# Gate and up projections of a fused FFN kernel: seven block products in place of eight, from the third chunk on

## The diff under test

Chunks 0 and 1 keep the old form (chunk 1 leaves its last two hidden tiles to be reduced later). From chunk 2 on, the stack of gate and up of one tile is read as a 2 x 2 block matrix, [[G1, G2], [U1, U2]] (two halves of the 512 features), times [[Y11, Y12], [Y21, Y22]] (halves of features by halves of tokens). Seven products of 128 x 256 by 256 x 256 are taken, each for the high and low part of its y operand: 28 matmuls of 256 columns. Of the seven weights three are blocks of gate and up, and four are sums, made once by GpSimd beside chunk 1, tested for exactness, kept in DRAM (`prep`) and streamed back in every chunk into the room of gate and up. Tiles go in six slots, five of two tiles and one of one.

```diff
+    FAST = 2
+    SLOTS = ((0, 1), (2, 3), (4, 5), (6,), (7, 8), (9, 10))
+    PROD = 7
...
+    FFN_SLOT, MIX_SLOT = 4, 4
+    P0_BANK, SPARE_BANK, SUM_BANK, UP_BANK = 0, 1, 2, 3
...
+        prep = nc.dram_tensor("prep", (P, TILES, PROD, W), F32).ap()
...
+            def load_part(s, first):
+                tiles, p = SLOTS[s], 4 * (s % 2) + (not first)
+                xs = slice(0, FIRST_PART) if first else slice(FIRST_PART, PROD)
...
+                             prep[:, tiles[0]:tiles[-1] + 1, xs, :].rearrange("p j x t -> p j (x t)")
+                             ).then_inc((first_part_in if first else rest_in)[s % 2], 16)
+
+            def reload(c, s, first):
+
+                sp.wait_ge(seven_done, seven(c, s, FIRST_PART if first else PROD))
+                load_part((s + 2) % len(SLOTS), first)
...
+            def product(c, s, x, psum, exact, first, last):
+
+                for j in range(len(SLOTS[s])):
+                    for k in range(2):
+                        for part in range(2):
+                            w, y = fast_weight(s, x, j, k), fast_y(x, part)[:, k * W:(k + 1) * W]
+                            mm = pe.matmul(psum[:, j * W:(j + 1) * W], w if exact else w.bitcast(F32),
+                                           y if exact else y.bitcast(F32),
+                                           start=first and j == 0 and k == 0 and part == 0,
+                                           stop=last and k == 1 and part == 1, skip_group_check=True)
+                mm.then_inc(seven_done, 1)
+
+            def slot(c, s, exact, fill, last=False):
...
+                elif s == MIX_SLOT + 1 and not last:
+                    pe.wait_ge(y_sum_done, pieces(4, c + 1, 2))
+                    pe.wait_ge(y_kept, pieces(3, c + 1, 1))
...
+                product(c, s, 0, p0, exact, True, False)
...
+                product(c, s, 1, p_up, exact, True, False)
+                fill(0)
+                ready(2)
+                pe.wait_ge(part_kept, kept(c, s, 1))
+                product(c, s, 2, p_sum, exact, False, False)
+                product(c, s, 3, p0, exact, False, True)
+                fill(1)
+                ready(4)
+                pe.wait_ge(rest_in[s % 2], loads(c, s))
+                pe.wait_ge(part_kept, kept(c, s, 2))
+                product(c, s, 4, p_sum, exact, False, False)
+                fill(2)
+                ready(5)
+                pe.wait_ge(part_kept, kept(c, s, 3))
+                product(c, s, 5, p_sum, exact, False, True)
+                fill(3)
+                ready(6)
+                pe.wait_ge(hid_done, hids(c, s, 1))
+                product(c, s, 6, p_up, exact, False, True)
+                fill(4)
...
+                slot(c, 0, exact, downs(c - 1, SLOTS[5], True, (0, 2, 2, 2, 2)))
+                slot(c, 1, exact, downs(c, SLOTS[0], False, (0, 1, 3, 3, 1)))
...
+                slot(c, 2, exact, downs(c, SLOTS[1], False, (0, 1, 3, 3, 1)))
+                slot(c, 3, exact, downs(c, SLOTS[2], False, (0, 0, 2, 4, 2)))
+                slot(c, 4, exact, with_ffn(downs(c, SLOTS[3], False, (0, 0, 1, 1, 2))))
                 if not last:
...
+                    fast_mix(c + 1)
+                    late = downs(c, SLOTS[4], False, (2, 1, 2, 2, 1))
+                else:
+                    late = downs(c, SLOTS[4], False, (0, 0, 2, 2, 4))
+                slot(c, 5, exact, late, last)
+                if last:
+                    for m in range(KD):
+                        for i in SLOTS[5]:
+                            down_one(c, i, m, exact)
...
+            def keep_p0(c, s, last=False):
+
+                act.wait_ge(seven_done, seven(c, s, 1))
...
+                act.activation(bank[SUM_BANK][:, width(s)], bank[P0_BANK][:, width(s)], ACT.Copy).then_inc(part_kept, 1)
+
+            def keep_sum(c, s, half):
+
+                act.wait_ge(seven_done, seven(c, s, 3 if half == 0 else 5))
+                act.wait_ge(hid_done, hids(c, s, 0))
+                act.activation(parts[half][:, width(s)], bank[SUM_BANK][:, width(s)], ACT.Copy).then_inc(part_kept, 1)
...
+            def up_sum(c, s, half):
...
+                dve.tensor_tensor(parts[half][:, width(s)], bank[UP_BANK][:, width(s)], parts[half][:, width(s)], ALU.add
+                                  ).then_inc(hid_done, 1)
...
+            def sum_half(half):
...
+                pool.tensor_tensor(s1, u1, u2, ALU.add).then_inc(half_summed, 1)
+                pool.wait_ge(half_summed, done + 1)
+                pool.tensor_tensor(s2, s1, g1, ALU.subtract).then_inc(half_summed, 1)
+                pool.tensor_tensor(s3, g1, u1, ALU.subtract).then_inc(half_summed, 1)
+                pool.wait_ge(half_summed, done + 2)
+                pool.tensor_tensor(s4, g2, s2, ALU.subtract).then_inc(half_summed, 1)
```

More of the change, by code:

```diff
@@ L54, in adaln_ffn_kernel @@
     HALVES = (slice(0, TOK // 2), slice(TOK // 2, TOK))
+    W = TOK // 2
     LOW = HALF * RANK
@@ L185, in adaln_ffn_kernel @@
         stored = [sem(f"stored{m}") for m in range(KD)]
+        a_kept = sem("a_kept")
+        sums_kept = [sem(f"sums_kept{i}") for i in range(2)]
+        first_part_in = [sem(f"first_part_in{i}") for i in range(2)]
+        rest_in = [sem(f"rest_in{i}") for i in range(2)]
         mix_done = sem("mix_done")
+        seven_done = sem("seven_done")
+        part_kept = sem("part_kept")
+        y_kept = sem("y_kept")
+        y_sum_done = sem("y_sum_done")
+        fast_y_hi_done = sem("fast_y_hi_done")
+        fast_y_lo_done = sem("fast_y_lo_done")
+        half_summed = sem("half_summed")
+        half_tested = sem("half_tested")
+        all_tested = sem("all_tested")
+        flag_all_done = sem("flag_all_done")
+        max_step = sem("max_step")
         gate_done = sem("gate_done")
@@ new lines, in halves, with y_psum @@
+        def halves(ap):
+            return ap.rearrange("p (k t) -> p k t", k=2)
+        def y_psum(c_naive, kk, half):
+            first = (2 - 2 * kk) if c_naive else 2 * kk
+            return banks[:, first:first + 2, HALVES[half]]
+        y11s, y21s, y22s, y12_11 = (halves(h[:, n, :]) for n in range(4))
+        y22_12 = halves(w_stage[:, 3, :])
+        y_t2, y_t4 = y11s, y22_12
+        Y_OPERAND = (y11s, y22_12, y_t2, y21s, y12_11, y22s, y_t4)
+        Y_ORDER = (0, 1, 3, 2, 4, 5, 6)
@@ new lines, in adaln_ffn_kernel, with of_tile, width, seven @@
+        parts = [hid[:, n, :] for n in range(2)]
+        gates = [gated[:, n, :] for n in range(2)]
+        def of_tile(i):
+            for tiles in SLOTS:
+                if i in tiles:
+                    j = tiles.index(i)
+                    return gated[:, :, j * W:(j + 1) * W], (j if len(tiles) == 2 else LAG)
+        def width(s):
+            return slice(0, len(SLOTS[s]) * W)
+        def seven(c, s, e):
+            return c * (PROD * len(SLOTS)) + (PROD * (s - FAST * len(SLOTS)) + e)
@@ new lines, in kept, with silus, hids, loads @@
+        def kept(c, s, e):
+            return c * (3 * len(SLOTS)) + (3 * (s - FAST * len(SLOTS)) + e)
+        def silus(c, s, e):
+            return c * (2 * len(SLOTS)) + (FAST * TILES + 2 * (s - FAST * len(SLOTS)) + e)
+        def hids(c, s, e):
+            return c * (4 * len(SLOTS)) + (FAST * TILES + 4 * (s - FAST * len(SLOTS)) + e)
+        def loads(c, s):
+            each = len(SLOTS) // 2
+            return c * (16 * each) + 16 * (s // 2 + 1 - FAST * each)
+        def pieces(per, c, e):
+            return c * per + (e - FAST * per)
@@ L293, in adaln_ffn_kernel, with half_sums, at_end @@
+        def half_sums(half):
+            return (sums[:] if half % 2 else w_stage[:, 3, :]).rearrange("p (x t) -> p x t", t=P)
+        def at_end(c, i):
+            return c == FAST - 1 and i in SLOTS[-1]
         block = ctx.enter_context(nc.Block())
@@ L319, in keep_split, with load_own @@
                 sp.wait_ge(ab_kept, 3 * 16)
-            def load_own(c):
-                for j in range(NB):
+            def load_own(c, which=slice(0, NB)):
+                for j in range(which.start, which.stop):
                     w = sp.value_load(ad_i[0:1, bass.ds(c * NB + j, 1)], min_val=0, max_val=ADAPTERS - 1)
@@ new lines, in _, with fast @@
+            sp.wait_ge(up_done, TILES + 8)
+            for n in range(2):
+                sp.wait_ge(sums_kept[n], TILES * 16)
+            for s in range(2):
+                load_part(s, True)
+                load_part(s, False)
+            def fast(c, last):
+                more = (lambda s, first: None) if last else (lambda s, first: reload(c, s, first))
+                reload(c, 0, True)
+                if not last:
+                    sp.wait_ge(mix_done, (c + 1) * KD)
+                    load_mix(c + 1)
+                reload(c, 0, False)
+                reload(c, 1, True)
+                reload(c, 1, False)
+                sp.wait_ge(h_done, c * KD)
+                load_own(c, slice(0, HALF))
+                reload(c, 2, True)
```

(263 more changed lines are left out.)

305 lines of the change are left out of this document (267 added, 38 removed).

## The computation

```python
x = x + ffn0(cond0(x))      # cond0: y = w[condition]-mixed channels of each batch
x = x + ffn1(cond1(x))      # cond1: h = x W^T + low-rank adapter of the batch; ffn1: int8-like quantised h times ternary weight

def ffn0(y):                # INTER = 1408, HIDDEN = 512
    g = einsum('th,ih->ti', y, gate_w) * gate_s     # gate_w, up_w, down_w hold -1, 0, 1
    u = einsum('th,ih->ti', y, up_w) * up_s
    return einsum('ti,hi->th', silu(g) * u, down_w) * down_s

def ffn1(h):
    scale = max(max(abs(h), axis=-1), 1e-5) / 127
    return (clip(round(h / scale), -128, 127) * scale) @ ternary(weight).T + bias
```

## Where the time went without the edit

| what | value |
|---|---|
| median of 3 runs | 676.63 us (676.04 to 677.48) |
| profiled execution | 677.02 us, its span 675.2 us |
| TensorE busy | 663.3 us, 98% of the span |
| TensorE's share of the chain that ended last | 96% |
| VectorE busy | 372.9 us, 55% |
| ScalarE busy | 206.8 us, 31% |
| GpSimd busy | 21.1 us, 3% |
| DMA, mean rate over the span | 77 GB/s |

### One profiled run, no edit

One profiled execution on the slowest core, in us unless ns is written; L12 is line 12 of the kernel. 1 busy time (PEld: TensorE's weight loads), 2 busy tenths in 40 slices (PEclk: granted clock), 3 DMA queues, 4 the chain that ended last, 5 costly groups with the idle time before them and its releaser, 6 DMA issues.

```text
span 675.2 us, 9680 instructions
## 1 busy us (share of the span) xinstructions
PE 663.3 (98%) x3212; PEld 544.1 (81%) x3212; DVE 372.9 (55%) x484; ACT 206.8 (31%) x319; POOL 21.1 (3%) x35
## 2 busy tenths in 40 slices
PE   7999999999999999999999999999999999999996
PEld 4888888788887888878888788887888788887885
DVE  4887736826277261863628535375543845257366
ACT  4663332124221242213422124221332124322251
POOL 2100001000010000100001000000001000010000
PEclk9999999999999999999999999999999999999999
DMA  7785433422034120450105401153101430024202
GB/s 259 239 302 166 75 83 48 93 79 72 0 58 112 48 70 0 70 145 3 70 6 76 136 23 47 16 77 124 65 5 29 64 124 1 0 44 82 94 3 62
DMA packets 94412, 51.82 MB, mean 77 GB/s; under 512 B 75282, under 2 KB 78370, under 8 KB 94130
## 3 DMA queue, kind: packets, MB, share of 16 engines
q1 hardware_dynamic: 93826, 50.55, 29.1%
q10 hardware_dynamic: 464, 0.85, 0.4%
q0 software_dynamic: 96, 0.05, 0.1%
HBM read 41.73 MB, written 9.70 MB: 76 GB/s over the span
## 4 chain that ended last, share of the span: by engine, by line
PE 96%; DVE 1%; SPq 1%; issue 1%; DMA 0%; ACT 0%; POOL 0%; DVEq 0%
PE bank L462 47%; PE acc L462 24%; PE bank L511 4%; PE bank L512 4%; PE bank L513 4%; PE bank L428 4%; PE bank L551 4%; PE bank L523 2%; PE bank L543 1%; PE bank L542 1%; PE bank L691 1%; PE acc L691 0%; DVE y_lo L883 0%; SPq L285 0%; DMA mixw<-mix_w 0%
## 5 line engine op out<-in xcount | busy, mean ns | idle before, releaser
L462 PE MATMUL bank<-y_hi,ffn 128*128 128x512 f32 x696 | 272.5, 392 | 2.1 <-POOL flags L1159 1.3
L462 PE MATMUL bank<-y_lo,ffn 128*128 128x512 f32 x696 | 271.0, 389 | 0.0
L462 PEld LDWEIGHTS bank<-y_hi,ffn 128*128 128x128 f32 x696 | 130.7, 188 | 30.8 <-issue 3.4
L462 PEld LDWEIGHTS bank<-y_lo,ffn 128*128 128x128 f32 x696 | 130.7, 188 | 26.9
L462 PE MATMUL acc<-hid_hi,ffn 128*128 128x512 f32 x352 | 137.6, 391 | 0.0
L462 PE MATMUL acc<-hid_lo,ffn 128*128 128x512 f32 x352 | 137.0, 389 | 0.0
L892 DVE SCALAR_TENSOR_TENSOR hid<-bank,vecs,gated 128x512 f32<-128x512 f32 x88 | 65.1, 740 | 93.6 <-PE bank L462 93.6
L790 ACT ACTIVATE hid_hi<-hid 128x512 fp32r<-128x512 f32 x88 | 55.6, 632 | 182.9 <-DVE hid L892 161.9
L781 ACT ACTIVATE gated<-bank,vecs 128x512 f32<-128x512 f32 x88 | 60.5, 687 | 133.0 <-PE bank L462 133.0
L898 DVE TENSOR_TENSOR hid_lo<-hid,hid_hi 128x512 fp32r<-128x512 f32 x88 | 60.9, 692 | 66.8 <-ACT hid_hi L790 66.8
L462 PEld LDWEIGHTS acc<-hid_hi,ffn 128*128 128x128 f32 x352 | 66.1, 188 | 13.5
(11 more groups left out here) (139 smaller groups left out, 542.8 us busy)
## 6 DMA issues: line engine op xcount, KB each, us to landing
xc<-x_cols SPq DMA_DIRECT2D x32, 256.0 KB, 3.7
b_own<-b_split SPq DMA_DIRECT2D x128, 64.0 KB, 2.2
out<-xc SPq DMA_DIRECT2D x32, 256.0 KB, 2.1
xr<-x_rows SPq DMA_DIRECT2D x7, 1024.0 KB, 5.1
a_own<-a_split SPq DMA_DIRECT2D x64, 64.0 KB, 2.4
xc<-ffn_w SPq DMA_DIRECT2D x4, 768.0 KB, 5.1
w_stage<-ffn_w SPq DMA_DIRECT2D x3, 768.0 KB, 5.6
h<-ffn_w SPq DMA_DIRECT2D x3, 768.0 KB, 6.0
```

Source lines behind the costliest of these rows:

```text
L462: mm = pe.matmul(psum, lhs[k][exact], part if exact else part.bitcast(F32), start=first and k == 0 and part is hi[k], stop=last and k == n ...
```

## Measured

Change in run time: +8.6%.

The kernel after takes 734.5 us (731.78 to 737.33, 4 runs) against 676.45 before: the ratio is 1.0856, 95% interval 1.0813 to 1.0899. It is 58 us slower, far outside the forecast range. The profiled execution took 731.78 us, its span is 729.9 us (675.2 before).

The account below looks back on a forecast made before the run. The prediction took TensorE to bound the kernel: 676.6 us, less 18.7 of matmul time, plus 13.5 of new waits (7.5, 3 and 3), gives 671.4. It forecast 671 us, range 659 to 685.

Parts of the forecast that it names:

- TensorE bounds the kernel and any new wait counts in full: Middle chunk: TensorE busy for all 81.00 us without removable waits, so only less matmul time helps; new waits count fully.
- The streamed weights "should arrive in time", at no cost: Weights streamed in each chunk while few transfers run (60 GB/s) should arrive in time; no time was added for them.
- GpSimd's sums "lie beside the second chunk", at no cost: GpSimd's making of the weight sums was placed beside the second chunk; no time was added for it.
- A tile saves 0.28 us, a chunk 3.1, six chunks 18.7: Gate and up: 28 matmuls of 256 columns replace 16 of 512, 3.34 us a tile against 3.62; 18.7 us saved.
- The wait after the mix, 1.5 us five times: Last slot's first product waits for two block copies and one subtraction, about 1.5 us beyond the mix, five times: 7.5.
- The one-tile slot, 0.5 us six times: Products of 0.48 us there are shorter than a copy: about 0.5 us each, six times, 3 us added.
- Entry to the third chunk and the end of the last, 3 us: Operands and hidden values are built there with little behind them: 3 us added.
- The strongest way to slower (0.8 us in each of 36 slots, 690 us): Slots wait for copies or sums queued behind ScalarE or VectorE work: 29 us, not 10.5; slower by over 0.2% had 0.32.

## Looking back

### Why the prediction was wrong

The kernel became 58 us slower (734.5 us against 676.45), where 671 us was forecast. The main cause is that TensorE, which had been busy for 98% of the span, now waits: its waits sum to 57.2 us, against 7.5 before. The change put weights, sums and operands into the in-order queues of the other four engines, and these delivered late. What single changes to the kernel took away shows it:

- Issuing the streamed weights ahead of the adapter's loads gave 19.7 us (one run).
- Pacing the copy of the unsummed blocks into DRAM over the second chunk gave 6 us (one run). Both together gave 25.6 us.
- Leaving the sums out of the second chunk on top of these, with a copy of gate and up in their place, gave another 11.6 us (the result is then not the reference's).
- Covering the handoff after the mix with down products gave another 6.4 us.

With all four the kernel took 690.9 us, still 14.4 above before. The steps of the forecast, one by one (a late chunk is one of the fifth to seventh):

- **TensorE bounds the kernel and any new wait counts in full.** Right: busy time hardly changed (663.3 to 667.6 us) while the span grew by 54.7 us.
- **The streamed weights "should arrive in time", at no cost.** This step failed. The transfer rate was there, but the room was free about 12 us before the transfer went out, because the one issuing queue was busy with twelve adapter loads for 11 us. TensorE waited six times for these weights, 15.6 us in all, two of them followed by some 3 us at half clock; with the order of issue changed all six waits are gone.
- **GpSimd's sums "lie beside the second chunk", at no cost.** This step failed worst: that chunk grew from 82.3 to 101.4 us. The sums' arithmetic is short (0.46 us a piece), but GpSimd waited 18.9 us for stores of earlier sums to land, ScalarE's silu stood 43.9 us behind stores that waited for GpSimd, and VectorE's tests of the sums stood ahead of its hidden values. Without sums, and with the copy paced, the chunk took 80.4 us.
- **A tile saves 0.28 us, a chunk 3.1, six chunks 18.7.** Too large. With transfers in time, gate and up of a late chunk took 38.4 us without their one wait, against 40.12 before: 1.8 us saved. Most of the matmuls of 256 columns followed one another at the 0.12 us that was forecast, but about 1.5 us went into short stops. The 88 down matmuls, cut into groups between them, lost 0.74 us (20.06 to 20.80), which was not in the forecast. Even with the handoff covered a late chunk gains almost nothing: 81.36 us against 81.72.
- **The wait after the mix, 1.5 us five times.** Right: 1.49 us, five times, 7.4 us in all.
- **The one-tile slot, 0.5 us six times.** Near: 0.75 us, six times, 4.5 us.
- **Entry to the third chunk and the end of the last, 3 us.** Too small. The named waits are 3.0 and 1.3 us, and a further 3.7 us at the start of the fourth chunk, whose cause the profile does not name.
- **The clock.** Not in the forecast. In seven stretches behind waits TensorE worked 24.5 us at 1.2 GHz, about 12 us of extra time (an estimate from windows); after the 3.7 us wait at the fourth chunk's start sixteen block matmuls took 3.46 us, where the same sixteen at 2.4 GHz in a late chunk took 2.07. This is why busy time did not fall although fewer columns were computed.
- **The strongest way to slower (0.8 us in each of 36 slots, 690 us).** Not what happened: of the handoffs between products only the two above (1.49 and 0.75 us) are named waits in the slots. Most of the waiting lay on queues that the sum had called free.

Left open: why TensorE stands for 3.7 to 5.4 us at the fourth chunk's start ("issue" in the profile); it did so in every kernel with block products. The place is always the same: TensorE's program loops over the third to seventh chunk, and the wait stands where the first pass ends and the program jumps back. The later passes show no such wait, and the kernel before has one of 0.6 us at the same place of its own loop. From 270 to 274.5 us, around this wait, the DMA view of the kernel after has two packets of instructions (packets, MB, share of 16 engines):

```profile
q8 instruction: 2, 0.03, 2.9%
```

That TensorE waits there for its own instructions was not tried. How much of the 14.4 us it and the half clock behind it make was not tried either. With all four edits it took 5.4 us; the other large named wait is one of 9.4 us for the first streamed weights, behind copies that in part only stand in for the sums.

### What to carry to other kernels

When a kernel is bound by one engine at 98%, cost a change by the queues that will feed it: for each new transfer ask which issuing queue it stands in, what stands ahead of it, and for how long (twelve small loads held it for 11 us here). Work called free "beside" another stage is free only if no engine on the path has to pass it in its own queue: a store that waits for another engine's sum, placed ahead of a silu, makes that sum part of the critical path. And a saving of an eighth of the columns can vanish in what comes between the matmuls: of 3.1 us forecast per chunk 1.8 were found, and the down matmuls cut into groups lost 0.7 of these again.

### What the hardware showed unexpectedly

GpSimd took 6.9 us from the end of an all-reduce to the start of its next elementwise sum, with nothing that the profile shows to wait for, where one sum follows another within 0.1 us. The all-reduce of the flag that follows the sums had 6.1 us ahead of it, of which at most the first 2.1 were a wait for VectorE's value (ready at 174.87 us; the all-reduce began at 178.84). From the kernel after, GpSimd's timeline:

```profile
121.60 1.81 POOL L1803 PARTITION_ALL_REDUCE per_token<-per_token  x1 [9.48 <-DVE per_token L1466]
130.33 0.45 POOL L1838 TENSOR_TENSOR w_stage<-ffn 128x128 f32<-128x128 f32 x1 [6.92 <-issue]
```

and, in GpSimd's view of waits (total us, times, longest), the one ahead of the flag:

```profile
POOL flag_all L1854 <- issue: 6.1, 1, 6.1
```

The Trainium skill, page "GPSIMD Engine Reference", section "2.1 Instruction dispatch", says that the first call of a freshly loaded kernel on this engine pays for loading its code, about 6 us, with no instruction shown. The gaps here are of that size; that they are this load was not tried.

GpSimd and VectorE slowed each other. While VectorE ran its 1024-element multiply, GpSimd's sums took 0.9 to 1.3 us instead of 0.46, and the multiply took 1.48 us, where it takes 1.21 in a late chunk without sums. From the kernel after, VectorE's timeline:

```profile
137.35 1.48 DVE L1499 TENSOR_TENSOR h<-h,per_token 128x1024 f32<-128x1024 f32 x1
```

and GpSimd's, in the same two microseconds:

```profile
137.82 1.32 POOL L1840 TENSOR_TENSOR sums<-sums,ffn 128x128 f32<-128x128 f32 x1
```

The Trainium skill, page "SBUF — State Buffer", section "Who interferes with whom", says that a VectorE instruction with two SBUF inputs contends with a GpSimd instruction that reads SBUF. The trace agrees: both grew.
